# Batched one-hots on VectorE, weighted by ScalarE, in the packing and tile stages of a graph layer

## What was changed

VectorE no longer writes one-hots chunk by chunk. In packing, one operation writes the row one-hots of up to seven chunks and one the unweighted tile one-hots; ScalarE multiplies these into the two payload parts of each chunk (`weighted_units`). There are 14 packing buffers in place of 7. The packed arrays are stored by tile, so that one VectorE operation writes the 11 destination one-hots of a tile and one its 11 source one-hots, and ScalarE weights the latter in place (`weighted_onehots`). TensorE waits for ScalarE's semaphores. The rest of the diff places the buffers.

```diff
--- before.py
+++ after.py
@@ -93,7 +93,7 @@
     NI = NBC // S4
     PU = 7
     BU = 3
-    NBUF = 7
+    NBUF = 14
     RB = 8
     RU = 3
     RS = S4
@@ -105,7 +105,7 @@
     PER = sum(cap for _, _, cap in SEGS)
     cols = [cap * NT for _, _, cap in SEGS]
     coff = [sum(cols[:s]) for s in range(NS)]
-    assert NBC % S4 == 0 and NPB % S4 == 0 and HC % RB == 0 and HC <= RB * RU * (PB0 - RS) and PU * S4 % NBUF == 0
+    assert NBC % S4 == 0 and NPB % S4 == 0 and HC % RB == 0 and HC <= RB * RU * (PB0 - RS) and PU * S4 % NBUF == 0 and NBUF % PU == 0
     XCH = 7
     CT = NT // XCH
     XA = 5
@@ -245,9 +245,10 @@
         kept = Q * G + 4 * HC
         kept_i, kept_lo_i = (part(scratch, kept + n * NC, [NC], i32) for n in range(2))
         kept_w, kept_d, kept_s = (part(scratch, kept + n * NC, [NC]) for n in range(2, 5))
+        kept_at = [sum(cap for _, _, cap in SEGS[:s]) for s in range(NS)]
+        by_tile = lambda v: v.rearrange("p (t c) -> p t c", c=PER)
         room = kept + 5 * NC
         assert room <= 5 * GP and 9 * GP + 10 * P <= 10496
-        onehot_row = [part(scratch, at, [P]) for at in [9 * GP + P * n for n in range(NBUF)]]
         iota_b = part(scratch, 11806, [148], bf16)
         after = part(scratch, 11880, [P], bf16)
         GRPS = ((0, 1), (1, 3), (3, NS))
@@ -280,14 +281,20 @@
         chosen = [part(hflat, HC * NT // 2 + RB * NT * n, [NT, RB]) for n in range(2)]
         p_at = HC * NT // 2 + 2 * RB * NT
         assert p_at <= EARLY * CT * D
-        payload = [[part(hflat, p_at + 2 * max(cols) * m, [2, n]) for m in range(NBUF)] for n in cols]
+        most = max(cols)
+        payload = [[part(hflat, 2 * most * m, [2, n]) for m in range(NBUF)] for n in cols]
+        row_at = 2 * most * NBUF
+        onehot_row = part(hflat, row_at, [NBUF, P])
+        onehot_tile = part(hflat, row_at + NBUF * P, [NBUF, most])
+        w_end = row_at + NBUF * (P + most)
         onehot_d = [part(hflat, n * PER * 256, [PER, P]) for n in range(2)]
         onehot_s = [part(hflat, n * PER * 256 + PER * 128, [PER, P]) for n in range(2)]
         aT = [part(hflat, 2 * PER * 256 + NS * P * n, [NS, P]) for n in range(2)]
-        n_at = p_at + 2 * max(cols) * NBUF
+        n_at = max(p_at, w_end, 2 * PER * 256 + 2 * NS * P)
+        assert w_end <= EARLY * CT * D
         near = part(hflat, n_at, [NS, D])
         own = [part(hflat, n_at + NS * D + D * n, [D]) for n in range(BU)]
-        assert 2 * PER * 256 + 2 * NS * P <= n_at and n_at + NS * D + BU * D <= NT * D
+        assert n_at + NS * D + BU * D <= NT * D
 
         window = part(arena, 0, [S4 * K, D])
         sums = part(arena, S4 * K * D, [S4 * K, D])
@@ -350,9 +357,10 @@
         s_tri, s_seg, s_hidx, s_oht, s_cnt, s_cntb, s_total, s_sel, s_cntt, s_over, s_scaled2 = (sem(n) for n in ("s_tri", "s_seg", "s_hidx", "s_oht", "s_cnt", "s_cntb", "s_total", "s_sel", "s_cntt", "s_over", "s_scaled2"))
         s_rank, s_chosen, s_ranked, s_odd = (sem(n) for n in ("s_rank", "s_chosen", "s_ranked", "s_odd"))
         s_unit, s_perm, s_packed = sem("s_unit"), sem("s_perm"), sem("s_packed")
+        s_unit_oh, s_weighted = sem("s_unit_oh"), sem("s_weighted")
         s_pair_oh, s_built, s_aT, s_app, s_fold = (sem(n) for n in ("s_pair_oh", "s_built", "s_aT", "s_app", "s_fold"))
         s_near, s_scattered, s_slow, s_slow_row, s_slow_in = (sem(n) for n in ("s_near", "s_scattered", "s_slow", "s_slow_row", "s_slow_in"))
-        CC = 30
+        CC = 31
         assert 16 * P * CC < 65536
         s_slow_out = [sem(f"s_slow_out{n}") for n in range(-(-HC // CC))]
         s_same = sem("s_same")
@@ -953,9 +961,30 @@
 
             def packed_out(s):
                 act.wait_ge(s_perm, ends[s])
-                nc.scalar.copy(kept_i[:, coff[s]:coff[s] + cols[s]], bank[4 + s % 4][:, 0:cols[s]])
-                nc.scalar.activation(kept_w[:, coff[s]:coff[s] + cols[s]], bank[4 + s % 4][:, cols[s]:2 * cols[s]], ACT.Copy,
-                                     scale=far[:, 3:4]).then_inc(s_packed, 1)
+                cap = SEGS[s][2]
+                at = slice(kept_at[s], kept_at[s] + cap)
+                nc.scalar.copy(by_tile(kept_i)[:, :, at], bank[4 + s % 4][:, 0:cols[s]].rearrange("p (t c) -> p t c", c=cap))
+                nc.scalar.activation(by_tile(kept_w)[:, :, at], bank[4 + s % 4][:, cols[s]:2 * cols[s]].rearrange("p (t c) -> p t c", c=cap),
+                                     ACT.Copy, scale=far[:, 3:4]).then_inc(s_packed, 1)
+
+            def weighted_units(b, bl):
+                act.wait_ge(s_unit_oh, (b - PB0) + 1)
+                flat_w = wT.rearrange("p q g -> p (q g)")
+                for k in range(min(PU, HC - PU * (bl - PB0))):
+                    c, cl = PU * b + (k - PU * PB0), PU * (bl - PB0) + k
+                    s, m = seg_of[cl], cl % NBUF
+                    cc = slice(c, c + 1) if isinstance(c, int) else bass.ds(c, 1)
+                    wait_from(act, s_perm, c - NBUF + 1)
+                    tile = onehot_tile[:, m, 0:cols[s]]
+                    nc.scalar.activation(payload[s][m][:, 0, :], tile, ACT.Copy, scale=hot[:, 3, cc])
+                    nc.scalar.activation(payload[s][m][:, 1, :], tile, ACT.Copy, scale=flat_w[:, cc]).then_inc(s_unit, 1)
+
+            def weighted_onehots(u, ul):
+                act.wait_ge(s_pair_oh, u + 1)
+                for c in range(PER):
+                    w = kept_w[:, PER * u + c:PER * u + c + 1] if isinstance(u, int) else kept_w[:, bass.ds(PER * u + c, 1)]
+                    last = nc.scalar.activation(onehot_s[ul % 2][:, c, :], onehot_s[ul % 2][:, c, :], ACT.Copy, scale=w)
+                last.then_inc(s_weighted, 1)
 
             def blocks_out(u, ul):
                 act.wait_ge(s_built, u + 1)
@@ -971,6 +1000,11 @@
                     b, bl = S4 * i + n, S4 * like + n
                     if bl == 1:
                         sums_out(0, 0)
+                    u, ul = tile_at(i, like, n)
+                    if 0 <= ul < NT:
+                        weighted_onehots(u, ul)
+                    if 0 <= bl - PB0 < -(-HC // PU):
+                        weighted_units(b, bl)
                     mix_out(i, n)
                     if bl >= 2:
                         sums_out(b - 1, (n - 1) % S4)
@@ -1265,14 +1299,19 @@
             def column(v, k, c):
                 return v[:, k, slice(c, c + 1) if isinstance(c, int) else bass.ds(c, 1)]
 
-            def spread(c, cl):
-
-                s, n = seg_of[cl], cl % NBUF
-                wait_from(dve, s_perm, c - NBUF + 1)
-                nc.vector.tensor_scalar(onehot_row[n], iota[:, :], column(hot, 0, c), None, ALU.is_equal)
-                nc.vector.tensor_scalar(payload[s][n][:, 0, :], iota_b[:, 0:cols[s]], column(hot, 1, c), column(hot, 3, c), ALU.is_equal, ALU.mult)
-                nc.vector.tensor_scalar(payload[s][n][:, 1, :], iota_b[:, 0:cols[s]], column(hot, 1, c),
-                                        hot_w[:, slice(c, c + 1) if isinstance(c, int) else bass.ds(c, 1)], ALU.is_equal, ALU.mult).then_inc(s_unit, 1)
+            def spread(b, bl):
+
+                cl = PU * (bl - PB0)
+                c, m, count = PU * b - PU * PB0, cl % NBUF, min(PU, HC - cl)
+                cc = slice(c, c + count) if isinstance(c, int) else bass.ds(c, count)
+                wait_from(dve, s_perm, c - NBUF + count)
+                nc.vector.tensor_tensor(onehot_row[:, m:m + count, :], iota[:, :].unsqueeze(1).broadcast_to([P, count, P]),
+                                        hot[:, 0, cc].unsqueeze(2).broadcast_to([P, count, P]), ALU.is_equal)
+                wait_from(dve, s_unit, c - NBUF + count)
+                width = max(cols[seg_of[cl + k]] for k in range(count))
+                last = nc.vector.tensor_tensor(onehot_tile[:, m:m + count, 0:width], iota_b[:, 0:width].unsqueeze(1).broadcast_to([P, count, width]),
+                                               hot[:, 1, cc].unsqueeze(2).broadcast_to([P, count, width]), ALU.is_equal)
+                last.then_inc(s_unit_oh, 1)
 
             def onehots(u, ul):
 
@@ -1285,14 +1324,10 @@
                     me.wait()
                     me.link(nc.vector.tensor_copy(kept_d, kept_i))
                 wait_from(dve, s_built, u - 1)
-                at = 0
-                for s, (_, _, cap) in enumerate(SEGS):
-                    for j in range(cap):
-                        c = cap * u + (coff[s] + j)
-                        c = slice(c, c + 1) if isinstance(c, int) else bass.ds(c, 1)
-                        nc.vector.tensor_scalar(onehot_d[ul % 2][:, at, :], iota[:, :], kept_d[:, c], None, ALU.is_equal)
-                        last = nc.vector.tensor_scalar(onehot_s[ul % 2][:, at, :], iota[:, :], kept_s[:, c], kept_w[:, c], ALU.is_equal, ALU.mult)
-                        at += 1
+                cc = slice(PER * u, PER * u + PER) if isinstance(u, int) else bass.ds(PER * u, PER)
+                for onehot, of in ((onehot_d, kept_d), (onehot_s, kept_s)):
```

(10 more changed lines are left out.)

## What the kernel has to compute

```python
def _L0_gnn_ref(x, edge_val, W, b, edge_row, edge_col):   # x: 6250 x 256, 100000 edges and self edges
    support = x @ W + b
    deg = jax.ops.segment_sum(vals, cols, num_segments=n)
    d_inv_sqrt = deg ** (-0.5)
    xs = support * d_inv_sqrt[:, None]
    msgs = xs[cols] * vals[:, None]
    agg = jax.ops.segment_sum(msgs, rows, num_segments=n)
    return agg * d_inv_sqrt[:, None]
x = x + _L0_gnn_ref(_layernorm(x), edge_weight, W, b, src, dst)     # dst (cols) is sorted
x = x + _L0_ffn_ref(_layernorm(x)[None], ...)[0]                    # two of eight experts, then a layernorm
```

## Where the time went without the edit

| | |
|---|---|
| time, median of 3 runs | 1655.09 us (1654.22 to 1655.95) |
| profiled execution, its own time | 1657.74 us |
| its span | 1656.1 us |
| PE, DVE, ACT, POOL busy | 87%, 83%, 38%, 64% of the span |
| granted TensorE clock, mean | 0.947 of full speed |
| scatters of GpSimd (L681) | 512, 801.6 us busy |
| DVE one-hots of the tile stage (L1293, L1294) | 539 each, 170.1 and 197.8 us busy |
| PE packing products (L1736) | 544 records, 155.7 us busy |
| PE tile products (L1748, L1759) | 133.4 and 178.0 us busy |

### Profiler output for the unedited kernel

How to read it: one execution, slowest core, us unless ns; L and a number is a source line. 1 busy time by engine, 2 the same in 40 slices (tenths; PEclk the granted TensorE clock), 3 DMA queues, 4 the chain that set the end, 5 groups by cost and what they waited for, 6 DMA issues and landing times.

```text
span 1656.1 us, 32622 instructions
## 1 busy us (share of the span) xinstructions
PE 1441.9 (87%) x8179; PEld 1168.6 (71%) x8179; DVE 1382.6 (83%) x4971; ACT 632.2 (38%) x1631; POOL 1066.0 (64%) x842
## 2 busy tenths in 40 slices
PE   5999967688998888999999899899945959999996
PEld 4777745455556666888878788788832429999996
DVE  5888878999999999998988989889724967777876
ACT  6777542221222222333333233332311655554443
POOL 6111138887777888888778777777882213666776
PEclk9999969989999998999999999999967979999998
DMA  9930067776566667777666666666669930000000
GB/s 299 411 124 0 1 187 90 91 108 81 76 82 87 89 90 100 97 100 100 94 89 93 89 91 91 92 89 93 93 74 249 334 114 1 26 25 25 25 25 29
DMA packets 156405, 167.86 MB, mean 101 GB/s; under 512 B 15477, under 2 KB 150306, under 8 KB 156296
## 3 DMA queue, kind: packets, MB, share of 16 engines
q0 software_dynamic: 73728, 67.14, 36.5%
q1 hardware_dynamic: 80704, 97.74, 17.8%
q10 hardware_dynamic: 1864, 1.85, 0.4%
HBM read 60.42 MB, written 106.12 MB: 101 GB/s over the span
## 4 chain that ended last, share of the span: by engine, by line
PE 46%; DMA 18%; issue 12%; DVE 11%; POOL 8%; ACT 2%; DVEq 1%; POOLq 1%; SPq 1%; ACTq 0%
DMA sums_d<-arena,rows_to 16%; PE bank L1880 8%; PE bank L1867 8%; POOL sums_d L681 7%; PE bank L1645 6%; PE bank L1759 5%; PE bank L1726 5%; PE bank L1748 3%; PE bank L1660 3%; PE bank L1716 2%; DVE hT L1238 2%; PE bank L1826 2%; DVE h L1294 2%; DVE h L1293 1%; DMA arena<-sums_d 1%
## 5 line engine op out<-in xcount | busy, mean ns | idle before, releaser
L681 POOL DMA_INDIRECT sums_d<-arena,rows_to x512 | 801.6, 1566 | 234.2 <-issue 111.1
L1726 PE MATMUL bank<-arena,hT 128*128 128x256 f32 x1024 | 267.2, 408 | 7.6 <-DMA arena<-table_d 7.6
L951 ACT COPY arena<-bank 128x512 f32<-128x512 f32 x256 | 150.1, 586 | 317.2 <-PE bank L1726 275.9
L648 POOL TENSOR_TENSOR rstd<-var,half_power 128x1 f32<-128x1 f32 (+2 forms) x87 | 62.9, 724 | 271.8 <-ACT var L880 139.7
L1726 PEld LDWEIGHTS bank<-arena,hT 128*128 128x128 f32 x1024 | 203.0, 207 | 35.2 <-issue 7.8
L1294 DVE TENSOR_SCALAR h<-iota,hT 128x128 f32<-128x128 f32 x539 | 197.8, 368 | 0.0
L1736 PE MATMUL bank<-h,hT 128*128 128x98 f32 (+2 forms) x544 | 155.7, 385 | 33.5 <-DVE h L1274 29.0
L942 ACT COPY hT<-bank 128x512 f32<-128x512 f32 x128 | 75.1, 586 | 276.7 <-PE bank L1716 276.0
L1759 PE MATMUL bank<-h 128*128 128x256 f32 x784 | 178.0, 378 | 0.0
L1716 PEld LDWEIGHTS bank<-hT 128*128 128x128 f32 x1024 | 140.9, 203 | 48.1 <-issue 34.7
L1293 DVE TENSOR_SCALAR h<-iota,hT 128x128 f32<-128x128 f32 x539 | 170.1, 316 | 0.0
(11 more groups left out here) (246 smaller groups left out, 2922.6 us busy)
## 6 DMA issues: line engine op xcount, KB each, us to landing
sums_d<-hT SPq DMA_DIRECT2D x40, 640.0 KB, 11.0
arena<-sums_d SPq DMA_DIRECT2D x96, 256.0 KB, 4.2
arena<-table_d SPq DMA_DIRECT2D x128, 128.0 KB
sums_d<-arena,rows_to POOLq DMA_INDIRECT x512
h<-table_d SPq DMA_DIRECT2D x56, 128.0 KB, 3.4
out_dram<-edge SPq DMA_DIRECT2D x12, 512.0 KB
table_d<-h SPq DMA_DIRECT2D x6, 896.0 KB, 4.2
x<-in_x_dram SPq DMA_DIRECT2D x5, 896.0 KB
```

Of the source, the lines that this page charges most:

```text
L681: pool.indirect_dma_start(out=sums_d[j], out_offset=bass.IndirectOffsetOnAxis(ap=rows_to[:, n, j:j + 1], axis=0), in_=sums[:, n * K + j, : ...
L951: nc.scalar.copy(sums[:, n * K + 2 * c:n * K + 2 * c + 2, :], bank[2 + c][:, :].rearrange("p (k n) -> p k n", n=D)).then_inc(s_sums, 1)
L1726: last = mm(bank[2 + c][:, (j % 2) * D:(j % 2 + 1) * D], mixT[:, n % 2, j, :], window[:, n * K + (j if gathered else 0), :], start=True, s ...
```

## Timing with the edit

Run time stayed within half a per cent, up by 0.15%.

The kernel after the change took 1658.12 us (median of 20 runs, 1653.55 to 1660.89), the kernel before 1655.34 us in the same comparison. The ratio is 1.0015, with a 95% interval of 1.0009 to 1.0022: within a fifth of a per cent of no change, on the slower side. The forecast had been 1622 us.

The account below looks back on a forecast made before the run. GpSimd's scatters were taken as the floor from 340 to 1200 us, with only waiting before them to free: 1655 - 11 (packing) - 22 (tile stage) = 1622 us, 8 times in 10 between 1602 and 1648.

Parts of the forecast that it names:

- The step that failed: 340 to 1200 us: the four scatters per block keep their time, 41.76 of 50 us where nothing holds them, as a floor.
- The price of VectorE's new operations: Packing: the two new operations take 2.6 us per block; tile stage: two of 1408 elements take at most 3.7 us.
- The ScalarE term: Packing: 14 instructions of about 0.3 us, 4.2 us per block; tile stage: 11 weightings, 3.3 us, fit into ScalarE's idle time.
- The rival with 0.4 us each: Packing: ScalarE's chain passes 8.5 us per block, 1.1 over the floor; late one-hots hold TensorE: 1670 us; slower overall 0.11.
- What the change frees: Waiting before scatters: 11 of 15 us counted as gained in packing, 22 in the tile stage, where 38 was the most.
- The strongest way to the other side: ScalarE, in order, weights before copying the products on; at 0.4 us per weighting the kernel takes 1670 us; slower overall 0.11.

## Afterwards

### Why the prediction was wrong

The main cause of the measured outcome: VectorE's new batched comparisons read two tensors in SBUF for 1.1 to 1.6 us, and a scatter that GpSimd starts meanwhile is held until the comparison ends. (A scatter is one of the 512 indirect DMAs by which GpSimd adds messages to the sums in DRAM.) 76 of 432 scatters between 340 and 1200 us were hit, at 2.30 us in place of 1.56. Over the kernel the 512 scatters took 853.3 us in place of 801.6, and this ate the 54.6 us of waiting that the change had taken away. With the comparisons at the same length but reading one tensor, the scatters took 1.56 us and the kernel 1598.66 us.

Point by point:

- The step that failed: the prediction took the scatters' own time as fixed (they "stay", "they are a floor") and put the effect of the new operations on them at nothing. They are the limit, as said, but they grew by 51.7 us. Their length isn't fixed: it depends on what VectorE runs at the moment a scatter starts. The prediction weighed the batched operations only by VectorE's own time. The Trainium skill, page "SBUF — State Buffer", section "Who interferes with whom", states that a VectorE instruction with two SBUF inputs contends with a GpSimd instruction that reads SBUF. The traces agree: 2.30 us against 1.56, and 1558 ns again with one input. The same section of the Trainium skill infers that a VectorE operation on two tensors (`tensor_tensor`) doesn't stall the making of DMA descriptors by GpSimd. The indirect scatters here were held by such operations; but they also take their row numbers from SBUF, and no run shows which part of a scatter is held, so for an indirect scatter that inference is no ground to expect none.
- The price of VectorE's new operations was right: 1.62 us for 1408 elements (at most 1.87 foreseen), 1.09 and 1.22 us in packing (2.6 foreseen for the pair, 2.3 measured).
- The ScalarE term, 0.3 us for each weighting of a one-hot, was right: in packing one follows the other by 0.31 us, and the eleven of a tile take 3.32 us. The rival with 0.4 us each, 1670 us, did not happen; with ten of the eleven weightings of each tile left out the kernel took 1649.60 us, 8.5 us less than with all, and 7.3 us of that are shorter scatters (846.0 us in place of 853.3).
- What the change frees was set too low. The prediction found 53 us of waiting before the scatters and counted 33 of them as gained, since ScalarE in packing and TensorE in the tile stage were taken to keep the rest. GpSimd's waiting fell by 54.6 us, and the kernel with one-tensor comparisons, whose scatters kept their length, took 1598.66 us, below the stated range of 1602 to 1648: an estimate for what the change would give without the hold.
- The strongest way to the other side was looked for on ScalarE, and a longer scatter wasn't among the rivals. Two errors of opposite sign, +51.7 us for the scatters' length and 22 us too little freed, turn the 1622 us into 1652. Of the 6 us that are left to the median, 4.5 lie in the executions that the sums are read from: that of the kernel before was 2.4 us above its median, that of the kernel after 2.1 us below. The rest isn't placed.

### What to carry to other kernels

Where GpSimd's indirect scatters set the pace, count what VectorE runs beside them. Here an operation with two SBUF tensors held up a scatter that started in it for the rest of its length (2.30 us in place of 1.56 on average), and one with a tensor and a per-partition scalar, or with one of its two tensors in PSUM, didn't. Where two SBUF tensors couldn't be avoided, pieces of some 0.6 us were the best (1630 us, with whole operations 1658), and a tight train of 0.2 us pieces was the worst (1751 us). And when a change takes an engine off the path and the time doesn't move, compare the mean duration of the untouched operation that is now the limit, before looking for a new wait: GpSimd was busier, not idler.

### What the runs showed of the hardware

- The hold is at the scatter's start: one that began 0.07 us ahead of a pair of 1.62 us comparisons took its usual 1.55 us beside them, and the 72 held ones that began inside an operation ended 1.41 to 1.50 us after it.
- The comparison didn't get longer in its turn: all 98 of 1408 elements took 1.61 to 1.63 us, the 70 that began while a scatter ran as well as the 28 that didn't.
- A comparison of two tensors of which one lies in PSUM (L1269, 0.69 us) held none of the 49 scatters that started in it: 1.55 us at most.
- A waiting scatter got in between two pieces of 0.57 us, but in 78 of 99 cases not between pieces of 0.2 us: there scatters took up to 4.8 us, until about 1.42 us after the whole train. With 0.33 us pieces 57 of 136 waited for the train's end. None got in at a piece other than the one it had met or the last.
- 128-wide comparisons of a tensor with a per-partition scalar, also some 0.2 us each and in long trains, left the scatters at 1.57 us in the kernel before and at 1.56 us in the one whose one-tensor operations were cut at every chunk (1625.99 us).
